# Second feed-forward: the tokens stand in TensorE and the weights stream in two column halves, with four scale buffers and a folding product

**Profile.** The page is one execution under the profiler, slowest core; times in us unless marked ns, Lnnn a source line. Parts: engine busy times, 40 slices in busy tenths (PEclk is TensorE's granted clock), DMA queues, the critical chain, the costliest instruction groups (busy, mean ns, idle before and its releaser), DMA issues.

```text
span 685.9 us, 10200 instructions; the slowest of 8 cores (678.4 to 685.9 us)
## 1 busy us (share of the span) xinstructions
PE 662.5 (97%) x3842; PEld 557.8 (81%) x3842; DVE 448.4 (65%) x830; ACT 340.2 (50%) x746; POOL 120.2 (18%) x122
## 2 busy tenths in 40 slices
PE   7899899999999999999999999999999999999996
PEld 3699688888888888898887788878888889868863
DVE  6777738777776777668685657625555338968533
ACT  3556527666665666556564234535667347511101
POOL 1100011222221222212121000000242235700000
PEclk9999999999999999999999989999999999999899
DMA  8466401111111111111103244403333536675900
GB/s 246 146 205 197 175 1 63 62 63 62 62 64 61 63 62 62 63 61 63 62 1 123 92 161 177 158 27 113 134 124 123 184 124 216 236 272 212 270 39 8
DMA packets 16576, 79.49 MB, mean 116 GB/s; under 512 B 2384, under 2 KB 3664, under 8 KB 9616
## 3 DMA queue, kind: packets, MB, share of 16 engines
q1 hardware_dynamic: 16528, 78.84, 33.6%
HBM read 78.70 MB, written 0.13 MB: 115 GB/s over the span
## 4 chain that ended last, share of the span: by engine, by line
PE 77%; DVE 12%; issue 5%; ACT 3%; DMA 3%; POOL 0%; SPq 0%; POOLq 0%; ACTq 0%; DVEq 0%
PE banks L768 17%; PE banks L770 17%; PE banks L769 17%; PE banks L1019 7%; PE banks L786 5%; PE banks L1108 3%; PE banks L975 3%; PE banks L790 2%; PE banks L1117 2%; DVE w_A_lo L1514 1%; DVE w_B_lo L1514 1%; PE banks L1050 1%; DMA raw_B<-in_w_v 1%; DVE PT_lo L1369 1%; ACT w_B_hi L1239 1%
## 5 line engine op out<-in xcount | busy, mean ns | idle before, releaser
L1760 POOL TENSOR_SCALAR prob<-prob,rinv 128x768 f32<-128x768 f32 x80 | 73.5, 921 | 338.0 <-DVE rinv L1548 338.0
L1324 ACT ACTIVATE PT_hi<-banks 128x384 fp32r<-128x384 f32 x160 | 69.9, 490 | 50.4 <-PE banks L1019 49.9
L1369 DVE TENSOR_TENSOR PT_lo<-banks,PT_hi 128x384 fp32r<-128x384 f32 x160 | 81.1, 548 | 0.9 <-ACT PT_hi L1324 0.8
L1019 PE MATMUL banks<-ident,prob 128*128 128x128 f32 x480 | 66.2, 274 | 2.3 <-DVE PT_lo L1369 1.6
L1536 DVE TENSOR_REDUCE nbias<-banks 128x1 f32<-128x768 f32 x64 | 60.0, 939 | 0.0
L1317 ACT ACTIVATE prob<-banks,nbias 128x768 f32<-128x768 f32 x64 | 58.0, 907 | 4.0 <-DVE nbias L1536 3.3
L1019 PEld LDWEIGHTS banks<-ident,prob 128*128 128x128 f32 x480 | 54.0, 140 | 5.6 <-issue 2.4
L768 PE MATMUL banks<-KX_hi,QX_hi 128*128 128x512 f32 (+1 forms) x160 | 55.6, 348 | 0.0
L769 PE MATMUL banks<-KX_lo,QX_hi 128*128 128x512 f32 (+1 forms) x160 | 54.0, 337 | 0.0
L770 PE MATMUL banks<-KX_hi,QX_lo 128*128 128x512 f32 (+1 forms) x160 | 54.0, 337 | 0.0
L768 PE MATMUL banks<-PT_hi,VX_hi 128*128 128x512 f32 (+1 forms) x144 | 53.0, 368 | 0.0
(11 more groups left out here) (292 smaller groups left out, 1614.6 us busy)
## 6 DMA issues: line engine op xcount, KB each, us to landing
raw_B<-in_w_o SPq DMA_DIRECT2D x15, 1024.0 KB, 5.5
raw_A<-in_w_q SPq DMA_DIRECT2D x12, 1024.0 KB, 5.1
scale<-in_scale_w SPq DMA_DIRECT2D x6, 1024.0 KB, 8.0
raw_A<-in_w_ex SPq DMA_DIRECT2D x4, 1024.0 KB, 4.8
raw_B<-in_w_ex SPq DMA_DIRECT2D x4, 1024.0 KB, 5.5
raw_A<-in_w_gu SPq DMA_DIRECT2D x6, 512.0 KB, 4.1
raw_Q<-in_w_q SPq DMA_DIRECT2D x3, 1024.0 KB, 9.5
pk<-in_packed_w SPq DMA_DIRECT2D x6, 512.0 KB, 7.0
```

Of the source, the lines that this page charges most:

```text
L1019: m = nc.tensor.transpose(t[:, m_ * P:m_ * P + P], probs(block, u)[:, kk:kk + P], ident[:, :])
L1324: copy(turned_probs(block, u, 0, half), src, ACT.Copy).then_inc(sem("hi"), 1)
L1369: tt_(dst, src, f32(hi_), ALU.subtract).then_inc(sem(done), 1)
L1760: nc.gpsimd.tensor_scalar(p[:, :], p[:, :], rinv[:, u % 4:u % 4 + 1], 1.0, ALU.mult, ALU.mult)\
```

**Timings so far.**

| what | us |
|---|---|
| median of three runs (683.36 to 687.0) | 686.88 |
| profiled execution, span of its slowest core | 685.9 |
| spans of its eight cores | 678.4 to 685.9 |
| PE busy in the span | 662.5 (97%) |
| DVE busy in the span | 448.4 (65%) |
| ACT busy in the span | 340.2 (50%) |

**Reference program.**

```python
def _L2_ffn_ref(x, w1, s1, w2, s2, w3, s3):
    GROUP = 64
    def dequant_q40(w, s, out_features, in_features):
        msb = w >> 4
        lsb = (w & 15 ^ 8) - 8
        g = jnp.concatenate([msb, lsb], axis=1).reshape(-1, GROUP)
        deq = g.astype(s.dtype) * s[:, None]
        return deq.reshape(out_features, in_features)
    dim = x.shape[-1]                                # 512
    hidden = w1.shape[0] * w1.shape[1] * 2 // dim    # 1376
    W1 = dequant_q40(w1, s1, hidden, dim)
    W3 = dequant_q40(w3, s3, hidden, dim)
    W2 = dequant_q40(w2, s2, dim, hidden)
    a = jnp.einsum('bsd,hd->bsh', x, W1)
    b = jnp.einsum('bsd,hd->bsh', x, W3)
    h = jax.nn.silu(a) * b
    return jnp.einsum('bsh,dh->bsd', h, W2)
...
x = x + _L2_ffn_ref(_layernorm(x, axis=-1), L2_ffn_w1, ...)
x = x + _L3_xattn_ref(_layernorm(x, axis=-1), ctx_4096, ...)
```

**Patch.** In `GT` the 64 tokens now stand, 64 columns wide, and 256 columns of weights stream past them. The two halves of the hidden columns are written to the lower and to the upper 64 partitions of one bank, so that the two matmuls use the two column halves of the array. Gate and up lie side by side in that bank. The product of silu and up is 128x256 instead of 128x512, and a new step `hT` turns it into `inT` (two transposes and a copy by ScalarE). In `D2` the twelve row tiles alternate between the two column halves, into the two halves of one bank; the two partial sums are added by a product with `both` in `fold`, which also carries the residual (its upper half is set to zero by GpSimd). Scales have four buffers, and those of chunks 4 and 5 are asked for in the attention ahead. The order of the steps is changed: each `GT` and `D2` stands nearer the chunks that it needs, and the loads for the cross-attention (`queries`, `rows`) are issued after the second `GT`.

```diff
@@ -78,6 +78,9 @@
 BUFFERS = 3
 
 
+SCALE_AT = (0, 1, 0, 1, 2, 3, 0, 1, 2, 3)
+
+
 
 
 SLOT = 2048
...
@@ -398,11 +401,11 @@
         b = of_output(g) if g < plain else []
         keys = split(("C", "w_xk", 0), 2)
         brought = {half - 1: [("PK", 0), ("SC", 0), ("PK", 1), ("SC", 1)], half + 1: [("SC", 2), ("PK", 3)],
-                   half + 2: [("SC", 3), ("PK", 4)]}.get(g, [])
+                   half + 2: [("SC", 3), ("PK", 4), ("SC", 4), ("SC", 5)]}.get(g, [])
         if g == n_kv - 1:
 
-            out += [("T", 2 * g), ("DM", 2, 0), ("Wp", g - 1), ("T", 2 * g + 1), ("DM", 2, 1), ("SC", 4), ("PK", 5), ("ck", 1),
-                    ("PP", g), ("DS", 3), ("PK", 6), ("DM", 3, 0), ("ck", 2), ("DM", 3, 1), ("SC", 5), ("fold4",)]
+            out += [("T", 2 * g), ("DM", 2, 0), ("Wp", g - 1), ("T", 2 * g + 1), ("DM", 2, 1), ("SC", 6), ("PK", 5), ("ck", 1),
+                    ("PP", g), ("DS", 3), ("PK", 6), ("DM", 3, 0), ("ck", 2), ("DM", 3, 1), ("SC", 7), ("fold4",)]
             continue
         out += [("T", 2 * g), *of("QN", g + 1), *s0, ("T", 2 * g + 1), *s1, *x0, *x1, *(scaled(g - half - 1) if g > half else []), *r0, *r1,
                 *([("Wo", g - 1)] if g else []), *of("KT", g + 2), *([("W", ("E", "w_o4", n_kv - 1)), ("PK", 2)] if g == half + 1 else []),
...
@@ -421,9 +424,9 @@
     def dequantised(n):
         return [("DS", n), *scaled(n)]
 
-    out = [("begin",), ("xT", 5), *dequantised(4), ("SC", 6), ("PK", 7), *dequantised(5), ("SC", 7), ("PK", 8), ("GT", 0),
-           *dequantised(6), ("SC", 8), ("PK", 9), *dequantised(7), ("SC", 9), ("GT", 1), ("W", queries), ("W", rows),
-           *dequantised(8), *dequantised(9), ("GT", 2), *[("D2", kind) for kind in range(4)]]
+    out = [("begin",), ("xT", 5), *dequantised(4), ("SC", 8), ("PK", 7), ("GT", 0), *dequantised(5), ("SC", 9), ("PK", 8), ("GT", 1),
+           ("W", queries), ("W", rows), ("hT", 0), *dequantised(6), ("PK", 9), ("GT", 2), ("hT", 1), *dequantised(7), ("hT", 2),
+           ("D2", 0), ("D2", 1), *dequantised(8), ("D2", 2), *dequantised(9), ("D2", 3)]
     return out + followed(6, [[("fold",)]])
 
 
...
@@ -460,7 +463,9 @@
         X = sb(ctx, "X", [P, TT, D])
         H = pair(ctx, "H", [P, KT, KV])
         raw = {s: sb(ctx, "raw_" + s, [P, SLOT]) for s in "AB"}
-        w = {"B": pair(ctx, "w_B", [P, SLOT])}
+        with ExitStack() as scope:
+            w = {"B": pair(scope, "w_B", [P, SLOT])}
+        scales_more = [sb(ctx, f"scale{i}", [P, SLOT]) for i in (2, 3)]
         ident = sb(ctx, "ident", [P, P])
         both = sb(ctx, "both", [P, P])
         ones = sb(ctx, "ones", [P, 2])
...
@@ -572,9 +577,10 @@
             dq9 = sb(scope, "dq9", [P, 3 * D])
             dq4 = sb(scope, "dq4", [P, SLOT])
             dq5 = sb(scope, "dq5", [P, SLOT])
-            inT = sb(scope, "inT", [P, HT, 2 * OWN])
+            inT = sb(scope, "inT", [P, HT, OWN])
+            sb(scope, "beside_inT", [P, HT, OWN])
             XP = sb(scope, "XP", [P, KT, OWN])
-            silu2 = [sb(scope, f"silu2{i}", [P, 4, OWN]) for i in range(2)]
+            silu2 = [sb(scope, f"silu2{i}", [P, 2 * P]) for i in range(2)]
             XC = sb(scope, "XC", [P, KT, OWN])
             QC = sb(scope, "QC", [P, KT, P])
             stat_c = sb(scope, "stat_c", [P, 7])
...
@@ -725,7 +731,7 @@
                 elif k in ("PK", "SC"):
                     n = step[1]
                     which, ch = CHUNKS[n]
-                    if n < (BUFFERS if k == "PK" else 2):
+                    if n < (BUFFERS if k == "PK" else 2) or (k == "SC" and n in (4, 5)):
 
                         sp.wait_ge(sem("g_full"), c.at("g_full"))
                         sp.wait_ge(sem("t_full"), c.at("t_full"))
...
@@ -740,7 +746,7 @@
                         sp.dma_start(pk[n % BUFFERS][:, 0:m], ins["packed_" + which][ch]).then_inc(sem(f"dma_pk{n % BUFFERS}"), 16)
                     else:
                         m = 3 * D if which == "w2" else SLOT
-                        sp.dma_start(scales[n % 2][:, 0:m], ins["scale_" + which][ch]).then_inc(sem(f"dma_scale{n % 2}"), 16)
+                        sp.dma_start(scale_of[SCALE_AT[n]][:, 0:m], ins["scale_" + which][ch]).then_inc(sem(f"dma_scale{SCALE_AT[n]}"), 16)
                 elif k == "begin" and block == 4:
                     sp.dma_start(bias_c[:, :, :], ins["b_cross"]).then_inc(sem("dma_bc"), 16)
                 elif k == "begin" and block == 5:
...
@@ -1099,24 +1105,38 @@
                     i = step[1]
                     if i == 0:
                         pe.wait_ge(sem("t_done"), c.at("t_done"))
-                    if i == 2:
-                        pe.wait_ge(sem("i_done"), 1)
-                    pe.wait_ge(sem("dq"), dequantised[2 * i + 1])
-                    for tile in range(4):
-                        for which in range(2):
-                            for kt in range(KT):
-                                m = nc.tensor.matmul(GU2[i % 2][which][:, tile * P:tile * P + P], dq[2 * i + which][:, kt * D + tile * P:kt * D + tile * P + P],
-                                                     two_copies(XP[:, kt, :]), start=kt == 0, stop=kt == KT - 1)
+                    for which in range(2):
+                        pe.wait_ge(sem("dq"), dequantised[2 * i + which])
+                        for kt in range(KT):
+                            for half in range(2):
+                                rows, at = slice(half * OWN, half * OWN + OWN), kt * D + half * 2 * P
+                                m = nc.tensor.matmul(Y[i][rows, which * 2 * P:which * 2 * P + 2 * P], XP[:, kt, :],
+                                                     dq[2 * i + which][:, at:at + 2 * P], start=kt == 0, stop=kt == KT - 1)
                     m.then_inc(sem("i_full"), 1)
+                elif k == "hT":
+
+                    i = step[1]
+                    t = bank_t()
+                    pe.wait_ge(sem("i_done"), i + 1)
+                    for n in range(2):
+                        m = nc.tensor.transpose(t[:, n * P:n * P + P], silu2[i % 2][:, n * P:n * P + P], ident[:, :])
+                    m.then_inc(sem("t_full"), 1)
+                    inner_at[i] = c.at("t_done", 1)
                 elif k == "D2":
                     kind = step[1]
 
                     pe.wait_ge(sem("dq"), dequantised[6 + kind])
-                    pe.wait_ge(sem("i_done"), max(2, (3 * kind + 2) // 4 + 1))
+                    pe.wait_ge(sem("t_done"), inner_at[(3 * kind + 2) // 4])
                     for m_ in range(3):
-                        m = nc.tensor.matmul(Y[0], inT[:, 3 * kind + m_, :], dq[6 + kind][:, m_ * D:m_ * D + D],
-                                             start=kind + m_ == 0, stop=kind == 3 and m_ == 2)
+                        n = 3 * kind + m_
+                        rows = slice(n % 2 * OWN, n % 2 * OWN + OWN)
+                        m = nc.tensor.matmul(Y[3][rows, :], inT[:, n, :], dq[6 + kind][:, m_ * D:m_ * D + D], start=n < 2, stop=n >= HT - 2)
                     m.then_inc(sem("d_full"), 1)
+                elif k == "fold":
+
+                    pe.wait_ge(sem("y_sum"), 1)
+                    g = bank_g()
+                    nc.tensor.matmul(g, both[:, :], x_turn[:, :], start=True, stop=True).then_inc(sem("g_full"), 1)
                 elif k == "ck":
                     dt = step[1]
                     w_ = weights("C")
...
@@ -1260,7 +1280,14 @@
                     copy(inner[i % 2][0][:, :], gated[:, :], ACT.Copy).then_inc(sem("hi"), 1)
                 elif k == "GT":
                     act.wait_ge(sem("i_full"), c.at("i_full", 1))
-                    copy(silu2[step[1] % 2][:, :, :], pairs_of(GU2[step[1] % 2][0])[:, :, 0, :], ACT.Silu).then_inc(sem("silu"), 1)
+                    copy(silu2[step[1] % 2][:, :], Y[step[1]][:, 0:2 * P], ACT.Silu).then_inc(sem("silu"), 1)
+                elif k == "hT":
+
+                    i = step[1]
+                    act.wait_ge(sem("t_full"), c.at("t_full", 1))
+                    dst = inT[:, 4 * i:4 * i + 4, :].rearrange("p (h t) n -> p t h n", h=2)
+                    src = T[c.even("t_full")][:, 0:2 * P].rearrange("p (t h n) -> p t h n", t=2, h=2)
+                    copy(dst, src, ACT.Copy).then_inc(sem("t_done"), 1)
                 elif k == "V":
                     _, m_, chunk = step
                     act.wait_ge(sem("g_full"), c.at("g_full", 1))
...
@@ -1395,20 +1422,22 @@
                         dve.wait_ge(sem("dma_x" + str(tt)), 16)
                     elif n == 4:
                         dve.wait_ge(sem("e_done"), c.at("e_done"))
-                    elif n == 5:
+                    elif n in (5, 6):
                         dve.wait_ge(sem("g_full"), c.at("g_full"))
                     else:
                         dve.wait_ge(sem("g_done"), c.at("g_done"))
-                    x = G[c.even("g_full", -1)] if n == 5 else x_turn[:, :] if n == 6 else X[:, tt, :]
```

(36 more changed lines are left out.)

**Outcome.** About level: a run takes 0.5% more time than it did.

With the change the kernel takes 689.12 us (median of eight runs, 686.95 at the least), and the kernel before, timed beside it, 685.48 us. The ratio is 1.005, with a 95% interval of 1.0026 to 1.0075: slower by half a per cent, 3.4 us, where 8 us less were forecast. In some executions the cores of one half of the chip get a lower clock and the time is longer: the medians here are over all executions, while the ratios, and the differences worked out from them, leave these out.

The account below looks back on a forecast made before the run. TensorE's two products bound the part before, VectorE after: last chunk at 645.7 us plus 1.4 us gives 647.1 us, 9.4 us gained; less 1.5 us for folding, 8 us off 686.9 us. Predicted 679.0 us, range 675.5 to 685.5 us.

Parts of the forecast that it names:

- TensorE as the bound: Before the change, the gate and up product (23.75 us) and down product (10.78 us), back to back, bound this part.
- the halves side by side: Two column halves of the array overlap: gate and up product takes 10.8 us, down product 5.4 us.
- VectorE then sets the end: After the change, VectorE's shifts and scalings set the end; last chunk ready at about 645.7 us, products starting at 622.0 us.
- 1 us of DMA waits: Term for DMA waits before the last chunk is ready: 1 us.
- The last quarter of the down product at 1.4 us: Term after the last chunk: the down product's last quarter adds 1.4 us, giving 647.1 us where it was 656.5 us.
- Folding at 1.5 us: The folding product, its wait and the copy of its result give back about 1.5 us of the gain.
- Scales: Four scale buffers mostly remove the 2.0 us of waiting for scales.
- The way to the other side: Halves run one after another, saving only 2 us; turning and folding add 4 us; 689 us. Slower by over 0.5%: 0.06.

**Why the prediction was wrong.**

**The main cause.** The kernel is 0.5% slower because the change issues the two 1 MB loads for the cross-attention ahead of the last packed chunk of weights. That chunk lands 14.8 us after its issue, VectorE waits 7.6 us for it in the mean of the eight cores (0.6 us before), and the last chunk is scaled 31.4 us behind the first gate product instead of 26.7 us. With these loads alone moved behind the chunk, the kernel takes 0.9932 of the time before (0.9914 to 0.995), against 1.005 with the change as it was: 8.1 us come back. The loads held the chunk up in two ways: SyncE, busy issuing them, asked for it 3.3 us after its buffer was free (profiled core), and it took 14.9 us to land instead of 10.4 us (means of eight cores). The Trainium skill, "DMA: Bandwidth & Descriptors", section "Queues, rings and completion order", says that a queue's descriptors are consumed in ring order on each DMA engine; by that rule what is issued first holds up what follows. The trace agrees, with 14.8 us for the chunk behind the loads and a wait of 0.3 us in the mean with it ahead.

**TensorE as the bound, and the halves side by side: right.** It was forecast that the gate and up product falls from 23.75 us to about 10.8 us because two column halves of the array work at the same time. The three groups take 11.1 us, 115 ns for a record of 256 columns where the whole array took 225 ns. The Trainium skill, "TensorEngine Tiling (Array Packing)", section "Key Properties", says that tiles can load weights and multiply in parallel; the trace agrees, for 32-bit floats too.

**VectorE then sets the end: right only with the other order.** The last chunk was forecast at 645.7 us for a start at 622.0 us, 23.7 us behind it (the terms given, 21.3, 1.2 and 1 us, add up to 23.5 us). With the loads behind the chunk it is 23.9 us in the mean. With the change as made it is 31.4 us, and what set the end was the transfer and not VectorE's work.

**The step that failed: 1 us of DMA waits.** VectorE's waits in this stage were put at 1 us. For packed chunks alone they came to 9.9 us in the mean of the eight cores, 7.6 us of it for the last chunk; with the loads behind that chunk they were 1.8 us. The prediction saw that the weights for the cross stage "now queue ahead of the last packed chunk" and gave the sentence no price. The page before had one: it shows 212 and 270 GB/s in its two slices from 617 to 652 us, and 2.1 MB at these rates are 8 to 10 us. VectorE had no other work left to hide them behind.

**The clock: not in the sum.** TensorE, idle from 643 us on in the profiled core, stood at one half of its clock (1.2 GHz, not 2.4) by 649 us. The last quarter of the down product takes 3.67 us instead of 1.93 us, the folding product 2.08 us instead of 1.13 us, and the stretch between the next two norms 18.6 us instead of 17.8 us: 3.5 us on a core, and the prediction had no term for it. It follows from the wait: removing the wait brought the clock back to full in the last quarter on five of eight cores. It is part of the 8.1 us: in the means of the profiled cores the other order took 7.5 us off the stretch up to the last scaled chunk, and 2.6 us off the two stretches behind it. What the clock alone costs the kernel was not isolated. With 24 spare products ahead of the wait the clock held on three cores only, and the kernel stayed at 1.0053 (1.0057 without them); with 36 it was full on all eight, but they ran up to 2.9 us into the real work, and the kernel stayed at 1.0052.

**The last quarter of the down product at 1.4 us: too small.** Even at full clock it takes 1.93 us, against 2.74 us on the whole array, and in the kernel as made 3.67 us. A quarter has three row tiles, and two of them fall in the same half of the array; two thirds of 2.74 us are 1.8 us, which fits, though no run here split a quarter evenly.

**Folding at 1.5 us: right at full clock only. Scales: right, and the wait was larger than taken.** At full clock the folding product and its handoff put 1.2 us between the sum and the norm, and the end of the kernel grows by another 0.2 us; at the half clock of the kernel as made they put in 2.1 us. The four scale buffers were to remove most of 2.0 us of waiting, but that row was only a part: the profiled core waited 3.6 us for scales before, and none was left. Going back to two buffers and later requests, with the loads in the better order, cost 4.9 us.

**The way to the other side: the number by luck.** The prediction named 689 us for the case that the two halves of the array run one after another. The kernel did take 689.1 us, but not for that reason: the halves overlap, and on the profiled core TensorE has nothing to do for 9 us.

**What stays open.** With the loads in the better order the stretch from the first gate product to the next norm is 6.9 us shorter than before in the mean (35.0 and 28.1 us), and 0.7 us are given back behind it; the kernel gains 4.7 us. In the profiled run the slowest core had a granted clock of 0.81 through nearly all of the stage, and its stretch took 30.3 us; whether that accounts for the remaining 1.5 us was not tried, and the two profiles come from sets of runs in which the kernel before differs by 3.7 us. Against the kernel with the change as made, profiled on the same chip, the stretch is 9.1 us shorter (37.2 and 28.1 us), and the kernel takes 8.6 us less.

**What to carry to other kernels.**

When an engine that bounded a stage is made twice as fast, list the transfers that the stage still needs in the order in which they are issued, and price each one that moves ahead of another in bytes over the rate that the stage shows, and in the time that its issuing takes (3.9 us for five pieces here). A load that is wanted 20 us later belongs behind one that is wanted next, even if its buffer is already free. Such a wait can cost twice: here TensorE came out of it at half clock, 3.5 us on a core.

**What the runs showed of the hardware that was not expected.**

- TensorE began products of the second column half ahead of products that stand before them in the program: with four products in a row for each half, 32 records took 4.7 us where strict alternation took 3.7 us, and not twice that.
- The half clock followed idle time. On a core that worked until 650.5 us and then waited to 654.1 us it was 1.00 at 650 to 653 us and 0.50 at 656 to 660 us, in the middle of real products.
- Products of ones held the clock at 1.00 as real work did, and brought it back where it had fallen (0.50 at 645 to 650 us, 1.00 from 655 us on), but they are in the way of the real product: 36 of them ran up to 2.9 us past the moment at which the data was ready.
